# The per-engine instruction lists ahead of a steady loop are joined with the loop's first turn and laid in a new order

**Profile.** One profiled execution on the slowest core, in us unless ns is written; L12 is line 12 of the kernel. 1 busy time (PEld: TensorE's weight loads), 2 busy tenths in 40 slices (PEclk: granted clock), 3 DMA queues, 4 the chain that ended last, 5 costly groups with the idle time before them and its releaser, 6 DMA issues. The chain is left out here.

```text
span 4365.8 us, 91653 instructions
## 1 busy us (share of the span) xinstructions
PE 4168.8 (95%) x29748; PEld 3120.9 (71%) x29748; DVE 3618.4 (83%) x7996; ACT 2591.8 (59%) x5684; POOL 3033.8 (69%) x8984
## 2 busy tenths in 40 slices
PE   5699999999999999999999999999999999998798
PEld 2477777777777777777777777777777777776465
DVE  6588888888888988888888988888888888886554
ACT  3466666666666666666666666666666666665221
POOL 1577777777777777777777777777777777776221
PEclk8899999999999999999999999999999999999899
DMA  4333333333333333332333333333333323331100
GB/s 138 70 85 86 69 84 76 90 85 67 82 92 87 72 81 77 88 95 67 82 92 89 73 79 78 87 96 67 84 88 89 88 64 81 83 77 41 69 15 25
DMA packets 877310, 342.30 MB, mean 78 GB/s; under 512 B 741920, under 2 KB 826400, under 8 KB 867616
## 3 DMA queue, kind: packets, MB, share of 16 engines
q1 hardware_dynamic: 876832, 336.43, 31.5%
HBM read 255.44 MB, written 80.86 MB: 77 GB/s over the span
## 5 line engine op out<-in xcount | busy, mean ns | idle before, releaser
L735 DVE SCALAR_TENSOR_TENSOR CV<-pp,CW,CV 128x1023 f32<-128x1023 f32 (+2 forms) x768 | 978.5, 1274 | 25.3 <-ACT CV L1126 18.3
L380 PE MATMUL pp<-A,W 128*128 128x512 f32 x2048 | 974.6, 599 | 13.6 <-DVE CV L735 12.1
L1410 POOL TENSOR_TENSOR UL<-UL,TM 128x126 f32<-128x126 f32 (+22 forms) x1984 | 737.5, 372 | 155.5
L1407 POOL TENSOR_TENSOR TM<-UL,XL 128x126 f32<-128x126 f32 (+22 forms) x1984 | 704.3, 355 | 140.8 <-issue 11.2
L1226 ACT ACTIVATE VS<-qa,EB 128x128 f32<-128x128 f32 x1024 | 320.3, 365 | 465.4 <-PE qa L507 465.4
L878 DVE SCALAR_TENSOR_TENSOR St<-St,TAB,kv 128x128 f32<-128x128 f32 x1024 | 309.5, 344 | 345.3 <-PE kv L517 340.3
L380 PEld LDWEIGHTS pp<-A,W 128*128 128x128 f32 x2048 | 368.1, 193 | 283.1 <-issue 269.0
L561 PE MATMUL emit<-Wo,NTr 128*128 128x256 f32 x2048 | 498.6, 386 | 2.3 <-ACT NTr L1259 2.3
L540 PE MATMUL emit<-Wz,A 128*128 128x256 f32 x2048 | 494.9, 384 | 0.8 <-DVE A L929 0.8
L561 PEld LDWEIGHTS emit<-Wo,NTr 128*128 128x128 f32 x2048 | 374.6, 190 | 93.0 <-issue 29.7
L1215 ACT ACTIVATE QE<-qa,TAB 128x128 f32<-128x128 f32 x1024 | 317.6, 362 | 175.2 <-PE qa L497 173.5
(11 more groups left out here) (231 smaller groups left out, 8789.3 us busy)
## 6 DMA issues: line engine op xcount, KB each, us to landing
GB<-gcd SPq DMA_DIRECT2D x64, 1024.0 KB, 5.5
W<-wqkv SPq DMA_DIRECT2D x256, 128.0 KB, 3.5
XL<-xb SPq DMA_DIRECT2D x128, 256.0 KB, 3.9
kb<-TB SPq DMA_DIRECT2D x256, 128.0 KB
K<-kb SPq DMA_DIRECT2D x64, 512.0 KB, 5.1
UL<-c_u SPq DMA_DIRECT2D x64, 256.0 KB, 3.0
xb<-X SPq DMA_DIRECT2D x512, 32.0 KB, 1.6
Wz<-wz SPq DMA_DIRECT2D x64, 256.0 KB, 4.8
```

What stands on the lines that cost most here:

```text
L380: ins = t.matmul(bk.pp[:, 512 * h:512 * h + 512], m.W[:, c, k, :], m.xnT[:, w // KH % 2, c, 512 * h:512 * h + 512], start=c == 0, stop=c == 1)
L735: v.scalar_tensor_tensor(m.CV[:, t, d:S], bk.pp[:, 0:S - d], m.CW[:, w % KH, t, 3 - d:4 - d], m.CV[:, t, d:S], ALU.mult, ALU.add).then_inc ...
L1407: gp.tensor_tensor(m.TM[:, 0:a, 0:b], m.UL[:, 0:a, k:k + 1].to_broadcast([128, a, b]), m.XL[:, k, k + 1:32].unsqueeze(1).to_broadcast([128 ...
L1410: gp.tensor_tensor(m.UL[:, 0:a, k + 1:32], m.UL[:, 0:a, k + 1:32], m.TM[:, 0:a, 0:b], ALU.subtract).then_inc(s["sub"], 1)
```

**Old kernel.**

| what | value |
|---|---|
| median of 3 runs | 4364.57 us (4364.55 to 4368.52) |
| the profiled execution | 4367.64 us, span 4365.8 us |
| TensorE busy | 4168.8 us (95% of the span) |
| VectorE busy | 3618.4 us (83%) |
| GpSimd busy | 3033.8 us (69%) |
| ScalarE busy | 2591.8 us (59%) |
| mean granted TensorE clock | 0.988 |

**Task.**

```python
mixed = einsum('bsh,ch->bsc', layernorm(x), W_qkv)        # then z, b, a likewise
conv = sum(pad(mixed)[:, k:k + Ss, :] * conv_w[:, k] for k in range(4))
q, k, v = split(silu(conv)); q, k = l2n(q), l2n(k)        # heads of 128
g = -exp(A_log) * softplus(a + dt_bias); beta = sigmoid(b)
# in chunks of tokens, per head:
A = -((k_beta @ k.T) * decay) * strict
Tm = solve_triangular(eye - A, eye)                       # unit lower triangle
u, kcd = Tm @ v_beta, Tm @ (k_beta * exp(gc))
# scan over the chunks, state St:
v_new = u_i - kcd_i @ St
out_i = (q_i * exp(g_i)) @ St + ((q_i @ k_i.T) * dec_i) @ v_new
St = St * exp(g_last) + (k_i * exp(g_last - g_i)).T @ v_new
normed = out * rsqrt(mean(out * out) + EPS) * norm_w * silu(z)
x = x + layernorm(normed @ W_out.T)
w = lut[idx]                                              # gate, up, down
x = x + layernorm((silu(h @ gate.T) * (h @ up.T)) @ down.T)   # h = layernorm(x)
```

**Change tried.** The list ahead of the loop and the turn u = 0 become one prologue on each of the five engines, in a new order of the same steps. The loop over `range(NU + 2)` becomes one over `range(1, NU - 2)` with an unchanged body, and the turns NU - 2 and later are written out in their old order without the calls that did nothing there. The steps themselves are the same but for SyncE's `table`, which takes its wait as an argument, with the store of ROWJ now a step of its own. Cut to the prologues:

```diff
--- before.py
+++ after.py
@@ -289,57 +289,76 @@
         for sem, n in (("cb", 16), ("lcl", 16), ("nws", 1), ("xnw", 32)):
             sp.wait_ge(s[sem], n)
 
-    def table(k):
-        q.dma_start(dr.tabd[:, :, k].rearrange("k p t r -> p k (t r)"),
-                    p.tabs[k].rearrange("p (k x) -> p k x", k=KH)).then_inc(s["tabw"], 16)
-
-    def loop():
-        ldx(0)
-        ldx(1)
-        index(0)
-        ldw(1, 1)
-        ui(0)
-        sp.wait_ge(s["egt"], 1)
-        table(EG)
+    def rows():
         sp.wait_ge(s["dtab"], 1)
         q.dma_start(dr.abd.rearrange("k p t r -> p k (t r)"),
                     p.tabs[ROWJ].rearrange("p (k x) -> p k x", k=KH)).then_inc(s["tabw"], 16)
-        sp.wait_ge(s["dtab"], 2)
-        table(NEG)
-        sp.wait_ge(s["egt"], 3)
-        table(EGLS)
+
+    def table(k, sem, n):
+        sp.wait_ge(s[sem], n)
+        q.dma_start(dr.tabd[:, :, k].rearrange("k p t r -> p k (t r)"),
+                    p.tabs[k].rearrange("p (k x) -> p k x", k=KH)).then_inc(s["tabw"], 16)
+
+    def loop():
+        index(0)
+        table(EG, "egt", 1)
+        rows()
+        kto(0)
+        table(NEG, "dtab", 2)
+        ui(0)
+        table(EGLS, "egt", 3)
+        ldx(0)
+        ldx(1)
+        ldw(1, 1)
+        table(EGLB, "egt", 4)
         ldw(1, 2)
         xo(0, 0)
-        sp.wait_ge(s["egt"], 4)
-        table(EGLB)
+        index(1)
         xo(0, 1)
+        ldg(1)
         xl(0)
-        ldg(1)
+        ldt(0)
         ldw(1, 3)
+        ldz(0)
         ldx(2)
         ldw(1, 0)
-        index(1)
-        ldz(0)
-        ldt(0)
-        decoded(0)
+        ldg(2)
         uo(0)
-        kto(0)
         kti(0)
         ldw(2, 1)
         nl(0)
-        ldg(2)
+        ldw(2, 2)
+        decoded(0)
         ui(1)
         kto(1)
-        kti(1)
         xo(1, 0)
+        index(2)
+        ldw(2, 3)
+        ldx(3)
         xo(1, 1)
         xl(1)
-        ldw(2, 2)
-        ldw(2, 3)
-        ldx(3)
+        ldz(1)
         ldo(0)
         ldw(2, 0)
-        for u in range(NU + 2):
+        decoded(1)
+        ldt(1)
+        uo(1)
+        ldg(3)
+        nl(1)
+        kti(1)
+        ldo(1)
+        ldw(3, 1)
+        kto(2)
+        ui(2)
+        kti(2)
+        xo(2, 0)
+        ldw(3, 2)
+        xo(2, 1)
+        ldw(3, 3)
+        ldw(3, 0)
+        ldx(4)
+        xl(2)
+        for u in range(1, NU - 2):
...
@@ -360,6 +379,16 @@
             ldw(u + 3, 0)
...
+        decoded(NU - 1)
+        ldo(NU - 1)
+        uo(NU - 1)
+        nl(NU - 1)
+        ldz(NU - 1)
+        sto(NU - 3)
+        sto(NU - 2)
+        sto(NU - 1)
         sp.wait_ge(s["dwd"], 16 * KH)
         sp.wait_ge(s["doa"], 32)
...
@@ -631,18 +660,89 @@
         pj(1, 1, 0)
         pj(1, 1, 1)
         tpv(0, 1, 1)
+        z(0, 0)
+        pj(1, 2, 0)
+        pj(1, 2, 1)
         nf(1)
-        pj(1, 2, 0)
         kq(1, 0)
+        ks(0, 0)
         kq(1, 1)
-        pj(1, 2, 1)
+        qs(0, 0)
+        pj(1, 3, 0)
         kq(1, 2)
+        pj(1, 3, 1)
         m1(0)
         kq(1, 3)
         m2(0)
-        pj(1, 3, 0)
-        pj(1, 3, 1)
-        for u in range(NU + 2):
+        tpv(1, 0, 0)
+        m3(0)
+        m34(0)
+        vn(0, 0)
+        sup(0, 0)
+        at(0, 0)
+        tpv(1, 0, 1)
+        ks(0, 1)
+        qs(0, 1)
+        pj(2, 0, 0)
+        vn(0, 1)
+        pj(2, 0, 1)
+        sup(0, 1)
+        at(0, 1)
+        tpv(1, 1, 0)
+        ks(0, 2)
+        qs(0, 2)
+        vn(0, 2)
+        sup(0, 2)
+        at(0, 2)
+        m4(0)
+        qs(0, 3)
+        ks(0, 3)
+        pj(2, 1, 0)
+        vn(0, 3)
+        pj(2, 1, 1)
+        sup(0, 3)
...
+        kq(2, 3)
+        ctp(0, 2)
+        pj(2, 3, 1)
+        op(0, 2)
+        for u in range(1, NU - 2):
...
@@ -717,6 +817,125 @@
             ctp(u, 2)
             pj(u + 2, 3, 1)
             op(u, 2)
+        m3(NU - 2)
+        ks(NU - 2, 0)
...
@@ -1009,27 +1228,61 @@
 
     def loop():
         tables()
+        lm(0, 0)
         x(0, 0)
         att(0, 0)
         x(0, 1)
         att(0, 1)
         x(0, 2)
         att(0, 2)
+        cvk(0, 2, 1)
         x(0, 3)
-        att(0, 3)
-        cvk(0, 2, 1)
         cvk(0, 2, 2)
         cvk(0, 2, 3)
-        lm(0, 0)
+        att(0, 3)
         lm(0, 1)
         cvk(0, 3, 1)
-        lm(0, 2)
         cvk(0, 3, 2)
         cvk(0, 3, 3)
+        lm(0, 2)
         lm(0, 3)
+        cvk(1, 0, 1)
+        cvk(1, 0, 2)
+        cvk(1, 0, 3)
         gmd(1, 0)
         gmd(1, 1)
-        for u in range(NU + 2):
+        s0(0)
+        tq(1)
+        cvk(1, 1, 1)
+        cvk(1, 1, 2)
+        cvk(1, 1, 3)
+        tk(1)
+        kra(1)
+        krb(1)
+        cvk(1, 2, 1)
+        x(1, 0)
+        lm(1, 0)
+        cvk(1, 2, 2)
+        att(1, 0)
+        cvk(1, 2, 3)
+        x(1, 1)
+        lm(1, 1)
+        att(1, 1)
+        vt(0)
+        x(1, 2)
+        att(1, 2)
+        lm(1, 2)
+        y1r(0)
+        x(1, 3)
+        att(1, 3)
+        lm(1, 3)
+        v10(0)
+        r_(0, 0)
+        cvk(1, 3, 1)
+        cvk(1, 3, 2)
+        ulr(0, 0)
+        cvk(1, 3, 3)
+        for u in range(1, NU - 2):
...
@@ -1104,6 +1357,168 @@
             ulr(u, 0)
             cvk(u + 1, 3, 2)
             cvk(u + 1, 3, 3)
+        state(NU - 3, 0)
+        core(NU - 3, 0)
+        r_(NU - 3, 1)
...
@@ -1317,9 +1732,37 @@
         cv0(0, 2)
         cv0(0, 3)
         vev(0, 0, 0)
+        cv0(1, 0)
         vev(0, 0, 1)
-        cv0(1, 0)
-        for u in range(NU + 2):
+        vev(0, 1, 0)
+        qt(1)
+        cv0(1, 1)
+        kt(1)
+        vev(0, 1, 1)
+        qsq(1)
+        ksq(1)
+        dec(1, 0)
+        cv0(1, 2)
+        dec(1, 1)
+        dec(1, 2)
+        dec(1, 3)
+        y1l(0)
+        qe(0, 0)
+        u12l(0)
+        u12r(0)
+        cv0(1, 3)
+        y2(0, 0)
+        vev(1, 0, 0)
+        vs(0, 0)
+        y2(0, 1)
+        vne(0, 0)
+        vev(1, 0, 1)
+        qe(0, 1)
+        vs(0, 1)
+        vne(0, 1)
+        cv0(2, 0)
+        sq(0, 0)
+        for u in range(1, NU - 2):
...
@@ -1480,11 +2051,10 @@
         gp.memset(m.N1[1][:], 0.0)
 
     def loop():
+        ixf(0)
         nk(0)
-        ixf(0)
         la(0, 0)
         la(0, 1)
-        la(0, 2)
         sub(0, 0)
         sub(0, 1)
         sub(0, 2)
@@ -1492,6 +2062,7 @@
         sub(0, 4)
         sub(0, 5)
         sub(0, 6)
+        la(0, 2)
         sub(0, 7)
         sub(0, 8)
         sub(0, 9)
@@ -1499,11 +2070,9 @@
         sub(0, 11)
         sub(0, 12)
         sub(0, 13)
-        la(0, 3)
         ng(0)
         sub(0, 14)
         sub(0, 15)
-        ixf(1)
         sub(0, 16)
         sub(0, 17)
         sub(0, 18)
@@ -1513,21 +2082,73 @@
         sub(0, 22)
         sub(0, 23)
         sub(0, 24)
+        la(0, 3)
         sub(0, 25)
         sub(0, 26)
         sub(0, 27)
         sub(0, 28)
         sub(0, 29)
         sub(0, 30)
+        ixf(1)
+        gm(2, 0)
         vsc(0, 0)
-        gm(2, 0)
-        gm(2, 1)
-        nk(1)
-        vsc(0, 1)
         la(1, 0)
         la(1, 1)
         la(1, 2)
-        for u in range(NU + 2):
+        gm(2, 1)
+        la(1, 3)
+        nk(1)
+        vsc(0, 1)
+        sub(1, 0)
+        ixf(2)
+        sub(1, 1)
+        sub(1, 2)
+        sub(1, 3)
...
+        for u in range(1, NU - 2):
...
```

More of the change, by code:

```diff
@@ L290, in start @@
             sp.wait_ge(s[sem], n)
-    def table(k):
+    def rows():
+        sp.wait_ge(s["dtab"], 1)
+        q.dma_start(dr.abd.rearrange("k p t r -> p k (t r)"),
+                    p.tabs[ROWJ].rearrange("p (k x) -> p k x", k=KH)).then_inc(s["tabw"], 16)
+    def table(k, sem, n):
+        sp.wait_ge(s[sem], n)
         q.dma_start(dr.tabd[:, :, k].rearrange("k p t r -> p k (t r)"),
@@ L296, in loop @@
     def loop():
+        index(0)
[5 more added lines that the diff above has]
+        table(EGLS, "egt", 3)
         ldx(0)
         ldx(1)
-        index(0)
         ldw(1, 1)
-        ui(0)
-        sp.wait_ge(s["egt"], 1)
-        table(EG)
-        sp.wait_ge(s["dtab"], 1)
-        q.dma_start(dr.abd.rearrange("k p t r -> p k (t r)"),
-                    p.tabs[ROWJ].rearrange("p (k x) -> p k x", k=KH)).then_inc(s["tabw"], 16)
-        sp.wait_ge(s["dtab"], 2)
-        table(NEG)
-        sp.wait_ge(s["egt"], 3)
-        table(EGLS)
+        table(EGLB, "egt", 4)
         ldw(1, 2)
         xo(0, 0)
-        sp.wait_ge(s["egt"], 4)
-        table(EGLB)
+        index(1)
         xo(0, 1)
+        ldg(1)
         xl(0)
-        ldg(1)
+        ldt(0)
         ldw(1, 3)
+        ldz(0)
         ldx(2)
         ldw(1, 0)
-        index(1)
-        ldz(0)
-        ldt(0)
-        decoded(0)
+        ldg(2)
         uo(0)
-        kto(0)
         kti(0)
@@ L362, in loop @@
             ldz(u + 1)
+        ldt(NU - 1)
+        sto(NU - 4)
+        decoded(NU - 1)
[6 more added lines that the diff above has]
+        sto(NU - 1)
         sp.wait_ge(s["dwd"], 16 * KH)
@@ L642, in loop @@
```

(552 more changed lines are left out.)

**Predicted.** The prediction took waits before the first scan, caused by SyncE's list order, to bound its start, with TensorE busy nearly all the time in the loop. 13.5 + 2 + 6 = 21.5 us; 4364.6 - 21.5 = 4343 us, between 4332 and 4355.

**After the run.** Run time stayed within half a per cent, down by 0.37%.

| | before | changed |
|---|---|---|
| median | 4366.85 us (4364.55 to 4368.52, 6 runs) | 4350.55 us (4346.94 to 4355.35, 6 runs) |
| ratio of the times, 95% interval | | 0.9963 (0.9950 to 0.9976) |
| span of the profiled execution | 4365.8 us | 4345.1 us (time 4346.94 us) |

A forecast was written before the change was run, and what follows sets the result against it.

The forecast's parts named there:

- The store of TB: SyncE's prologue: stored right behind the first tables, it lets VectorE transpose the next unit's keys at 126.1 us, 13.5 us less.
- The convolution ahead of the last x: VectorE's prologue: the third tile's convolution, placed ahead of the last x, uses about 2 us of VectorE's waiting there.
- The first solve: Prologue: no longer waits for the second table add, which ended at 102.3 us; should start some 4 us earlier.
- The chunk product ahead of m2: TensorE's prologue: m2 need not stand behind a chunk product that waited 6.34 us for VectorE; about 6 us.
- the change is worth what it takes off the time at which the first scan begins: Whole kernel: loop turns and tail keep their cost, so the first state update near 159 instead of 180.61 us is the gain.
- The rival named in the prediction: SyncE's new list only moves the wait, to the solve's input or turn 0's projections; all 21 us given back, 4368 us.

**Why the prediction was right on the whole, and where it missed.**

The forecast was a gain of 21.5 us, to 4343 us, in a range of 4332 to 4355. Measured were 4350.55 us and a gain of 16.2 us (10.5 to 21.8). The direction and the place were right. Of the three terms of the sum the largest held, one came out too large and one too small, and those two misses partly cancelled, which is luck; what turn 0 gives back was not in the sum.

**The main cause.** Ahead of the loop the old order of the lists held the first scan back at two places, and the new order shortens both. The first is SyncE's list: it issued the store that frees the buffer TB behind the store of the first triangular solve. The transpose of the next unit's keys therefore began at 139.60 us, 13.5 us after its operand was ready; in the changed kernel it begins at 125.62. With only that store moved, the kernel before takes 4360.61 us, 11.4 us less (7.0 to 16.2). The second is the way from the transpose to the first state update, 31.9 us instead of 41.0. Three convolution steps of VectorE, 3.9 us, stood between the solve's result and the last chunk product, for which TensorE waited 6.34 us ahead of the product m2, and a projection of 5.51 us stood on TensorE between m2 and the next step of the inverse, m3. With the new lists on the other four engines and SyncE's list left old, 4358.97 us are reached, 12.7 us less (7.0 to 18.4). So each half alone gives most of the gain, and the two overlap.

With only the new stretch of convolutions and projection put back, the changed kernel takes 4369.43 us, 0.9997 of before (0.9988 to 1.0007): nothing of the gain is left. The way is 44.9 us long then, and turn 0 takes 62.0 us instead of 54.5 before. As the kernel before keeps 11.4 us with this stretch old and the store moved, the stretch is not the cause by itself; the rest of the new order only pays together with it.

The old place of the store stood 58 us behind the new one, 133.52 us against 75.47, with nothing to wait for but its turn in the list. The Trainium skill, "DMA: Bandwidth & Descriptors", in the part "Anatomy of one DMA — SWDGE (gpsimd) path", says that a wait on a semaphore happens on the issuing sequencer before dispatch, and that the DMA engines themselves don't wait. The trace of this SyncE queue agrees: what stood behind the store of the solve went out 1.33 us after it, at 133.52 us.

**The store of TB, forecast at 13.5 us.** Right: VectorE's wait for the store is gone and the transpose starts 14.0 us earlier. With this store alone put back in the changed kernel, the transpose waits 12.16 us for it again and turn 0 ends 13.0 us later; in time that kernel rises by 4.4 us, which is within the noise of the two ratios. The store was not free. SyncE took 6.12 us to issue its four parts there while the tables were written, against 3.57 in the old place, and that put off the loads behind them.

**The convolution ahead of the last x, forecast at 2 us.** Not found. The operand of the transpose was ready at 124.53 + 1.06 = 125.59 us instead of 126.06, but in two other traces with the same lists up to there it was ready at 127.2 and 127.3 us, so no gain is resolved.

**The first solve, forecast to start some 4 us earlier.** Missed, and the sum didn't count it. GpSimd's wait for the table add did go, but its input XL was issued at 95.51 us instead of 90.90, behind the TB stores and a load of GB, and the solve began at 102.23 us in both kernels. In the kernel before, moving that table add alone starts the solve at 96.58 us and ends turn 0 3.7 us earlier, because there the TB store waits for the solve. The two remedies overlap: an early store makes an early solve worth little.

**The chunk product ahead of m2, forecast at 6 us.** Right mechanism, too small: the way from the transpose to the first state update lost 9.1 us. The forecast read the one wait of 6.34 us in front of the last product. It left out the wait of 2.20 us for the product before, and the projection of 5.51 us behind m2, which the new order does while the solve's result is on its way: m1 and m2 are over within 3.4 us (144.4 to 147.8 us, before 157.3 to 168.8), and m3 starts 1.9 us behind them instead of 5.4. What each of the two moves is worth by itself was not measured.

**The step that failed: "the change is worth what it takes off the time at which the first scan begins".** The first state update came 23.1 us earlier, where 21.5 were forecast (14.0 at the transpose and 9.1 on the way behind it). But turn 0 then took 59.26 us instead of 54.47, and 18.3 us were left at its end. Part of the 4.8 us given back comes from the new place of the 1 MB load of GB, between the second solve's store and its read-back: with this load issued ahead of the store, turn 0 takes 56.2 us and ends 1.6 us earlier, VectorE doesn't wait 2.70 us, and the granted clock from 200 to 210 us stays at 1.00 (2.4 GHz) instead of 0.83. With SyncE's old list under the other new lists turn 0 takes 55.6 us, which points to SyncE's new list as well. The rival named in the prediction said that this list only moves the wait, to the solve's input or into turn 0. Both happened, in small: the first solve's input came too late for the earlier start, and turn 0 lost 4.8 us and not 21, though behind another load than the rival named. TensorE was idle from 199.7 to 201.4 us, and the granted clock behind it was 0.58 from 202 to 206 us, mostly at the lower level of 1.2 GHz. TensorE was busy without a break there, and from 206 to 208 us the grant was 0.99. The Trainium skill, "TensorE: Matmul & The Clock Gate", in Part 1 on the HAM clock gate, says that the throttled state is the default and that activity lifts it. The trace agrees in that the grant came back under unbroken work.

**From 18.3 to 16.2 us.** The difference is not resolved, as the interval of the gain is 10.5 to 21.8 us. At the end of turn 0 the order of the loop is the same in both. The rest takes 4128.3 to 4137.9 us in the eight traces, in part because the turns longer than 61.09 us add up to 8 us in one trace and 14 in another. That spread is more than half the gain, so the marks in the traces carry the decomposition and the times only the totals. The long turns are mostly the same ones in all eight traces, five apart; what lengthens them stays open.

**What to carry to other kernels.**

A queue that issues in order is a resource with a critical path of its own: look in its list for a step that could go early and stands behind one that waits, and price it by the first engine that idles for it. When a start-up phase is laid anew, sum the gain at the end of the first full turn, not at the first useful step: here a load that moved with it fell between the store and the read-back of the next hand-over through memory. Work that waits for nothing, such as a projection, belongs into the wait for a hand-over and not behind it. Remedies on one chain don't add up: at the end of turn 0 the TB store alone saved 9.2 us and the compute lists alone 11.9, both together with the rest 18.3.

**What was not expected of the hardware.**

Issuing the same four stores of TB took SyncE 3.57 us at 133 us and 6.12 us at 75 us, where the tables were being written. The DMA engines were about equally busy in both stretches, at a share of 0.82 from 133.0 to 137.2 us in the kernel before and 0.87 from 75.5 to 81.6 us in the changed one, but moved 125 and 198 GB/s; what makes the issue longer is not shown.

A wait of TensorE of 1.7 us was followed by 4 us at a grant of 0.58. Without it, and without the 2.70 us of VectorE's waiting ahead of it, turn 0 was 3.1 us shorter, of which 1.6 us are seen at its end; each number is from one pair of traces.
